# Eight-core transformer block: coefficient chain, order and width of the last output pieces, placement of late transposes and idle-time products

**Profile.** The page is one execution under the profiler, slowest core; times in us unless marked ns, Lnnn a source line. Parts: engine busy times, 40 slices in busy tenths (PEclk is TensorE's granted clock), DMA queues, the critical chain, the costliest instruction groups (busy, mean ns, idle before and its releaser), DMA issues.

```text
span 3103.8 us, 56106 instructions; the slowest of 8 cores (3078.3 to 3103.8 us)
## 1 busy us (share of the span) xinstructions
PE 2963.5 (95%) x21094; PEld 2007.9 (65%) x21094; DVE 2020.7 (65%) x3196; ACT 1074.7 (35%) x1763; POOL 411.1 (13%) x780
## 2 busy tenths in 40 slices
PE   4999999998899999999999999999999999999995
PEld 3888888744344444444444444478888888888883
DVE  8788888734466531344444444477777799798886
ACT  5777777654461100122222222212121213222222
POOL 0111111200001111111111111111111111111110
PEclk8999999999998999999999999999999999999997
DMA  8999999999886789788988999889999887999886
GB/s 253 141 158 156 161 153 159 148 125 159 220 247 123 125 130 153 130 144 145 142 140 138 150 153 156 140 267 209 221 232 217 206 290 194 226 247 253 228 265 236
DMA packets 160645, 569.54 MB, mean 183 GB/s; under 512 B 19153, under 2 KB 45297, under 8 KB 152562
## 3 DMA queue, kind: packets, MB, share of 16 engines
q0 software_dynamic: 101760, 414.34, 73.7%
q1 hardware_dynamic: 50986, 139.64, 14.1%
q10 hardware_dynamic: 7632, 11.97, 2.0%
HBM read 773.58 MB, written 132.14 MB: 292 GB/s over the span
## 4 chain that ended last, share of the span: by engine, by line
PE 82%; DMA 9%; DVE 5%; issue 2%; ACT 1%; DVEq 0%; SPq 0%; ACTq 0%; POOL 0%; POOLq 0%
PE ps L828 29%; PE ps L1068 27%; PE ps L930 13%; PE ps L995 3%; PE ps L1039 2%; DMA pool<-downbf 2%; DMA pool<-projw 1%; DMA pool<-wconv 1%; PE ps L760 1%; DMA moesp<-pool 1%; PE ps L817 1%; PE ps L748 1%; DMA pool<-xpad 1%; DMA pool<-wq 1%; DVE pool L1424 1%
## 5 line engine op out<-in xcount | busy, mean ns | idle before, releaser
L1068 PE MATMUL ps<-pool 128*128 128x256 bf16 x8960 | 981.7, 273 | 18.8 <-DVE pool L1788 18.7
L1068 PEld LDWEIGHTS ps<-pool 128*128 128x128 bf16 x8960 | 875.0, 98 | 125.5 <-issue 24.0
L828 PE MATMUL ps<-pool 128*128 128x512 bf16 x4368 | 944.0, 379 | 1.5 <-DVE pool L1659 0.8
L828 PEld LDWEIGHTS ps<-pool 128*128 128x128 bf16 x4368 | 427.0, 98 | 517.5 <-issue 4.1
L930 PE MATMUL ps<-pool 128*128 128x256 bf16 x4608 | 504.1, 273 | 5.8 <-DVE pool L1483 3.9
L930 PEld LDWEIGHTS ps<-pool 128*128 128x128 bf16 x4608 | 450.4, 98 | 59.5 <-issue 7.4
L1782 DVE TENSOR_TENSOR pool<-pool 128x1024 bf16<-128x1024 bf16 x320 | 220.4, 689 | 180.0 <-PE ps L1068 129.4
L1281 ACT ACTIVATE pool<-ps 128x512 f32<-128x512 f32 x156 | 93.0, 597 | 529.4 <-PE ps L828 380.3
L710 POOL DMA_DIRECT2D pool<-downbf x260 | 137.2, 528 | 687.8 <-PE ps L1068 630.2
L1788 DVE TENSOR_TENSOR pool<-pool 128x1024 bf16<-128x1024 bf16 x320 | 218.6, 683 | 0.4
L1286 ACT ACTIVATE ps<-ps 128x512 f32<-128x512 f32 x128 | 74.5, 582 | 304.7 <-DVE ps L1704 123.3
(11 more groups left out here) (238 smaller groups left out, 2918.0 us busy)
## 6 DMA issues: line engine op xcount, KB each, us to landing
pool<-downbf POOLq DMA_DIRECT2D x260, 512.0 KB, 7.8
pool<-wconv POOLq DMA_DIRECT2D x144, 512.0 KB, 11.7
pool<-upw POOLq DMA_DIRECT2D x128, 512.0 KB, 10.5
downbf<-downw POOLq DMA_DIRECT2D x118, 512.0 KB, 12.5
pool<-xpad SPq DMA_DIRECT2D x15, 2048.0 KB, 10.4
pool<-downw POOLq DMA_DIRECT2D x60, 512.0 KB, 8.9
pool<-fc1w POOLq DMA_DIRECT2D x32, 512.0 KB, 9.7
x2sp<-pool SPq DMA_DIRECT2D x8, 2048.0 KB, 9.2
```

The costliest lines, as they stand in the source:

```text
L828: it = te.matmul(pbf[pair_bank(j, i)], w[:, k * 128 : (k + 1) * 128], x[:, k * 512 : (k + 1) * 512], start=(k == 0), stop=(k == 15))
L1068: it = te.matmul(pbf[down_bank(f, i)][:, p * 256 : (p + 1) * 256], dfm7[:, 2 * gr + a, fi, p * 128 : (p + 1) * 128], b[:, a, bi], start=(g ...
```

**Starting point.**

| | us |
|---|---|
| median of 3 runs | 3188.46 |
| lowest, highest run | 3109.63, 3472.59 |
| profiled execution | 3104.86 |
| its span (slowest core, core 3) | 3103.8 |
| spans of the 8 cores | 3078.3 to 3103.8 |
| PE busy | 2963.5 (95%) |
| DVE busy | 2020.7 (65%) |
| ACT busy | 1074.7 (35%) |
| PE's share of the chain that ended last | 82% |

**Task.**

```python
# x: (2, 4096, 4096) float32
x = x + layernorm(attn(layernorm(x)))    # conv of width 3, 16 heads in blocks of 128, proj_w
x = x + layernorm(ffn(layernorm(x)))
# ffn(t):
#   h      = relu(t @ up_w) ** 2;              shared = h @ down_w
#   moe    = (t @ fc1_w) @ expert_w * sum(top2(t @ gate_w))
#   routed = moe @ fc2_w
#   return layernorm(shared + routed, ln_gamma, ln_beta)
# then the residual's layernorm once more:
#   ffn_out = layernorm(ffn(...))
```

**Patch.** Five things are changed. (1) `coefs_a` to `coefs_d` reach the same coefficients in fewer dependent steps; instructions that need not be waited for go through `tick` instead of `step`, and one part of the variance is formed early, in the up stage. (2) In the last stage the diagonal products of a piece come first and the outer product last. (3) The output is cut into 10 pieces, the first two and the last two 1024 columns wide and the others 2048, instead of 8 pieces of 2048. (4) Between the last down product and the four small transposes TensorE runs 44 products of 128x512 whose result nobody reads, in groups of 8, 12, 16 and 8, each behind a semaphore of the coefficient work. (5) The transposes of the last two tiles are put between halves of the fc1 heads, and the second four gate products ahead of the wait for all evictions.

```diff
 CVT = CVT_PRE + KEPT
+TAIL = ((0, 0, 1024), (0, 1024, 1024), (0, 2048, 2048), (1, 0, 2048), (1, 2048, 2048), (2, 0, 2048), (2, 2048, 2048),
+        (3, 0, 2048), (3, 2048, 1024), (3, 3072, 1024))
 FC1_HEAD = ((0, 0), (1, 0), (0, 1), (1, 1))
...
         sy.dma_start(x2f[3], dx2sp[7]).then_inc(x2l[3], 16)
-        for c in range(8):
-            t, pc = c // 2, c % 2
+        for c, (t, c0, w) in enumerate(TAIL):
             sy.wait_ge(sem["to"], c + 1)
-            sy.dma_start(dout[(4 + t) * 128 : (5 + t) * 128, pc * 2048 : (pc + 1) * 2048],
-                         x2f[t][:, pc * 2048 : (pc + 1) * 2048]).then_inc(sem["od"], 16)
+            sy.dma_start(dout[(4 + t) * 128 : (5 + t) * 128, c0 : c0 + w], x2f[t][:, c0 : c0 + w]).then_inc(
+                sem["od"], 16)
         for i in range(2):
             sy.wait_ge(fo[i], 128)
-        sy.wait_ge(sem["od"], 128)
+        sy.wait_ge(sem["od"], 16 * len(TAIL))
...
-    def pe_fc1_head(te, p):
+    def pe_fc1_head(te, p, kh):
         m, h = FC1_HEAD[p]
-        for kh in range(2):
-            loaded(te, 2 * m + kh)
-            for j in range(16):
-                k = kh * 16 + j
-                it = te.matmul(pbf[4 + p % 4], wslot[slot_of(2 * m + kh)][:, j * 128 : (j + 1) * 128],
-                               t2T[h][:, k * 512 : (k + 1) * 512], start=(k == 0), stop=(k == DC - 1))
-        it.then_inc(sem["m1"], 1)
+        loaded(te, 2 * m + kh)
+        for j in range(16):
+            k = kh * 16 + j
+            it = te.matmul(pbf[4 + p % 4], wslot[slot_of(2 * m + kh)][:, j * 128 : (j + 1) * 128],
+                           t2T[h][:, k * 512 : (k + 1) * 512], start=(k == 0), stop=(k == DC - 1))
+        if kh == 1:
+            it.then_inc(sem["m1"], 1)
...
             pe_gate(te, t)
-        for g in range(4):
-            pe_t2_group(te, 6, g)
+        pe_t2_group(te, 6, 0)
+        pe_t2_group(te, 6, 1)
         te.wait_ge(sem["pev"], 40)
         te.wait_ge(sem["pea"], 24)
-        pe_fc1_head(te, 0)
-        pe_fc1_head(te, 1)
-        for g in range(4):
-            pe_t2_group(te, 7, g)
+        pe_fc1_head(te, 0, 0)
+        pe_t2_group(te, 6, 2)
+        pe_t2_group(te, 6, 3)
+        pe_fc1_head(te, 0, 1)
+        pe_fc1_head(te, 1, 0)
+        pe_t2_group(te, 7, 0)
+        pe_t2_group(te, 7, 1)
+        pe_fc1_head(te, 1, 1)
+        pe_t2_group(te, 7, 2)
+        pe_t2_group(te, 7, 3)
+        for t in range(4, 8):
+            pe_gate(te, t)
         te.wait_ge(sem["tgv"], 16)
         te.wait_ge(sem["tga"], 16)
-        for t in range(4, 8):
-            pe_gate(te, t)
-        pe_fc1_head(te, 2)
-        pe_fc1_head(te, 3)
+        for p in range(2, 4):
+            for kh in range(2):
+                pe_fc1_head(te, p, kh)
         for j in range(GF):
...
                         it.then_inc(sem["bg"], 1)
+        te.wait_ge(sem["cpy"], 7 * 16)
+        for ready, n in (("da", 8), ("du", 12), ("cva", 16), ("cvb", 8)):
+            if ready == "da":
+                te.wait_ge(sem["da"], 60)
+            elif ready == "du":
+                te.wait_ge(sem["du"], 64)
+            else:
+                te.wait_ge(sem[ready], 2)
+            for _ in range(n):
+                te.matmul(pbf[0].rearrange("p (a c) -> p a c", a=4), id_bf, id_bf.unsqueeze(1).broadcast_to([128, 4, 128]),
+                          start=True, stop=True)
         te.wait_ge(sem["tc"], 1)
...
         it.then_inc(sem["tr2"], 1)
-        te.wait_ge(sem["gb4"], 32)
-        te.wait_ge(sem["trw"], 1)
-        for c in range(8):
-            t, pc = c // 2, c % 2
+        te.wait_ge(sem["ut"], 32)
+        for c, (t, c0, w) in enumerate(TAIL):
             if c >= 2:
                 te.wait_ge(sem["to"], c - 1)
-            for j in range(4):
-                cs = slice(pc * 2048 + j * 512, pc * 2048 + (j + 1) * 512)
-                te.matmul(pbf[4 * (c % 2) + j], crow[:, t * 128 : (t + 1) * 128], gb4[:, cs],
-                          start=True, stop=False)
             for h in range(2):
-                if pc == 0:
+                if c0 == 0:
                     te.wait_ge(sem["tw"], 2 * t + h + 1)
-                if c == 0 and h == 0:
-                    te.wait_ge(sem["ut"], 32)
-                for j in range(4):
-                    it = te.matmul(pbf[4 * (c % 2) + j], udiag[:, t, h], utail[:, 4 * pc + j, t],
-                                   start=False, stop=(h == 1))
+                for j in range(w // 512):
+                    te.matmul(pbf[4 * (c % 2) + j], udiag[:, t, h], utail[:, c0 // 512 + j, t],
+                              start=(h == 0), stop=False)
+            if c == 0:
+                te.wait_ge(sem["gb4"], 32)
+                te.wait_ge(sem["trw"], 1)
+            for j in range(w // 512):
+                it = te.matmul(pbf[4 * (c % 2) + j], crow[:, t * 128 : (t + 1) * 128],
+                               gb4[:, c0 + j * 512 : c0 + (j + 1) * 512], start=False, stop=True)
             it.then_inc(sem["tq"], 1)
...
             se.wait_ge(sem["cvb"], ps + 1)
-            se.activation(cf[4], cf[3], AF.Ln, bias=EPS, scale=1.0).then_inc(sem["ach"], 1)
+            se.activation(cf[4], cf[3], AF.Ln, bias=gstat[:, 5:6], scale=1.0).then_inc(sem["ach"], 1)
             se.wait_ge(sem["ach"], ach.up())
...
+        def tick(ins):
+            ins.then_inc(sem["vch"], 1)
+            vch.up()
+
         def step(ins):
...
                 ve.wait_ge(sem["gsp"], 1)
-                ve.tensor_copy(gstat[:, 0:5], pbf[0][:, 0:5])
+                step(ve.tensor_copy(gstat[:, 0:5], pbf[0][:, 0:5]))
+                step(ve.tensor_scalar(gstat[:, 6:7], bm, bm, None, ALU.mult))
+                step(ve.scalar_tensor_tensor(gstat[:, 5:6], b2m, EPS, gstat[:, 6:7], ALU.add, ALU.subtract))
             blocks_rest(j)
...
             ve.wait_ge(sem["pd"], FB * (ps + 1))
+            mean, sq1, ug = csum[:, 0], csum[:, 1], csum[:, 4]
             step(ve.reduce_sum(csum, part, axis=AX.X))
-            s1, s2, u1, u2, ug, ub = (csum[:, i] for i in range(6))
-            step(ve.tensor_scalar(cf[0], s1, 1.0 / D, None, ALU.mult))
-            step(ve.tensor_tensor(cf[8], cf[0], cf[0], ALU.mult))
-            ve.scalar_tensor_tensor(cf[1], s2, 1.0 / D, cf[8], ALU.mult, ALU.subtract).then_inc(sem["cva"], 1)
+            step(ve.tensor_scalar(csum, csum, 1.0 / D, None, ALU.mult))
+            tick(ve.tensor_tensor(cf[8], mean, mean, ALU.mult))
+            tick(ve.scalar_tensor_tensor(cf[9], mean, gm, csum[:, 2], ALU.mult, ALU.subtract))
+            tick(ve.scalar_tensor_tensor(cf[11], mean, gbm_, csum[:, 5], ALU.mult, ALU.subtract))
+            step(ve.tensor_tensor(cf[10], mean, ug, ALU.mult))
+            ve.tensor_tensor(cf[1], sq1, cf[8], ALU.subtract).then_inc(sem["cva"], 1)
...
-            s1, s2, u1, u2, ug, ub = (csum[:, i] for i in range(6))
-            step(ve.tensor_scalar(cf[9], cf[0], gm, None, ALU.mult))
-            step(ve.scalar_tensor_tensor(cf[9], u1, 1.0 / D, cf[9], ALU.mult, ALU.subtract))
-            step(ve.tensor_tensor(cf[10], cf[0], ug, ALU.mult))
-            step(ve.scalar_tensor_tensor(cf[10], cf[10], -2.0, u2, ALU.mult, ALU.add))
-            step(ve.tensor_scalar(cf[11], cf[8], g2m, None, ALU.mult))
-            step(ve.scalar_tensor_tensor(cf[10], cf[10], 1.0 / D, cf[11], ALU.mult, ALU.add))
-            step(ve.tensor_scalar(cf[11], cf[0], gbm_, None, ALU.mult))
-            step(ve.scalar_tensor_tensor(cf[11], ub, 1.0 / D, cf[11], ALU.mult, ALU.subtract))
+            tick(ve.scalar_tensor_tensor(cf[10], cf[10], -2.0, csum[:, 3], ALU.mult, ALU.add))
+            tick(ve.tensor_tensor(cf[0], cf[9], cf[9], ALU.mult))
+            step(ve.scalar_tensor_tensor(cf[11], cf[9], bm, cf[11], ALU.mult, ALU.subtract))
+            step(ve.scalar_tensor_tensor(cf[10], cf[8], g2m, cf[10], ALU.mult, ALU.add))
+            step(ve.tensor_tensor(cf[10], cf[10], cf[0], ALU.subtract))
...
             ve.wait_ge(sem["cra"], ps + 1)
-            step(ve.tensor_tensor(cf[9], cf[9], cf[2], ALU.mult))
-            step(ve.tensor_scalar(cf[9], cf[9], bm, None, ALU.add))
             step(ve.tensor_tensor(cf[10], cf[10], cf[2], ALU.mult))
             step(ve.scalar_tensor_tensor(cf[10], cf[11], 2.0, cf[10], ALU.mult, ALU.add))
-            step(ve.tensor_tensor(cf[10], cf[10], cf[2], ALU.mult))
-            step(ve.tensor_tensor(cf[11], cf[9], cf[9], ALU.mult))
-            step(ve.tensor_scalar(cf[10], cf[10], b2m, None, ALU.add))
-            ve.tensor_tensor(cf[3], cf[10], cf[11], ALU.subtract).then_inc(sem["cvb"], 1)
+            ve.tensor_tensor(cf[3], cf[10], cf[2], ALU.mult).then_inc(sem["cvb"], 1)
+            tick(ve.tensor_tensor(cf[9], cf[9], cf[2], ALU.mult))
+            step(ve.tensor_tensor(cf[0], csum[:, 0], cf[2], ALU.mult))
...
             ve.wait_ge(sem["crb"], ps + 1)
-            step(ve.tensor_tensor(cf[5], cf[2], cf[4], ALU.mult))
-            step(ve.scalar_tensor_tensor(cf[6], cf[5], -1.0, cf[0], ALU.mult, ALU.mult))
```

(17 more changed lines are left out.)

**After the run.** Faster: a run takes 0.57% less time than it did.

The changed kernel took 3091.41 us (median of 4 runs, 3087.22 to 3093.35). Four runs of the kernel before, taken beside them, have a median of 3151.84 us, but that contains disturbed executions, and all ratios here, and the medians under the experiments, are of undisturbed runs alone. The ratio is 0.9943, 95% interval 0.9925 to 0.9962. That is some 18 us less (12 to 23), within 2% but clear of the measurement.

The account below looks back on a forecast made before the run. TensorE was taken to bound nearly the whole kernel, with gains only at its waits or low clock: fc1 and the last 45 us. 3104.9 - 3.5 (fc1) - 11 (end) = 3090 us, given as 3091, range 3078 to 3165.

Parts of the forecast that it names:

- same: Whole kernel: time differs by at most 2% from the kernel before; chance 0.81, against faster 0.15 and slower 0.04.
- the range up to 3165 us: Whole kernel: range 3078 to 3165 us, reaching up because runs of the kernel before spread far, median 3188.
- fc1: 3.5 us predicted: At fc1: head products and earlier tiles' gates fill TensorE waits of 2.23 and 1.26 us, about 3.5 us less.
- What follows passes it on: Stages behind fc1: bound by TensorE, so the 3.5 us saved at fc1 shorten the whole kernel.
- Coefficients: 3 us predicted: Behind the last reduction: some 26 dependent steps of 0.29 us each become about 15, 3 us less than 7.5.
- The end: 11 us predicted: Last stage: 10 us from an earlier, faster output, plus about 1 us from the half-wide last store.
- with TensorE kept busy: Output: busy TensorE, diagonal products first and a half-width first piece start the first eviction some 4 us after the coefficients.
- its way to slower: Unread products fail to hold the clock; with all pieces at low clock, 96 products take 41 us, end near 3118.
- Pieces: 96 products in 22 us predicted: Output: at full clock, 0.23 us each, the 96 products need about 22 us.
- The forecast end near 3089 us: Output: the last eviction ends near 3089 us instead of 3099.8, 10 us less.
- the 1 us forecast for it: End of the output: the half-wide last store gives about 1 us more, although stores already use 0.92 of the DMA engines.

**Why the prediction was wrong, and met the time by errors that cancel.**

The measured gain is 13 to 18 us of some 3100 us, and its main cause is the new order at fc1: that part alone gave a ratio of 0.9965 (0.9935 to 0.9994) and shortened the stage there (first gate product to last head product, mean of the cores) from 50.4 to 42.8 us. The rest comes from the end, 3 to 5 us. These stages add up to 10 to 13 us; where a gain beyond 13 us would lie was not found. That the predicted 3091 us and the measured 3091.41 us agree is luck: a term that was too small and one that was too large cancel in part, and absolute times differ by several us between executions. With almost no change there, the stretch between fc1 and the last reduction took from 2065 to 2072 us, mean of the cores, in seven profiles: of the kernel before, of the changed one (two) and of four partial or varied changes.

- **What would come of it.** The prediction's sum had 14.5 us less, 0.5%, and it gave 0.81 to "same", a difference within 2%, and 0.15 to a faster kernel. The difference is within 2%, but as a forecast of no clear difference "same" failed: the kernel is faster, clear of the measurement (0.9943, interval 0.9925 to 0.9962; again 0.9957, 0.9943 to 0.9971). The step that failed is the reason given for the range up to 3165 us and for chances of more than 2%: it took the spread of three runs, 3109.63 to 3472.59 us, for the uncertainty, while the comparison has an interval of 0.2% to either side and the four runs of the changed kernel lie within 6.1 us.
- **fc1: 3.5 us predicted, 7 us measured.** The prediction added up two waits of TensorE, 2.23 and 1.26 us, and by the windows the idle time did shrink by 3.2 us. This step failed in size: it put the low clock at nothing here, although it named the clock at fc1 as a place to gain. Before, the granted clock fell behind the gate products and stayed at 0.51 from 933 to 943 us, with 2.5 us of idle time inside; head products ran at half rate until then. With head products right behind the first transposes the low stretch is under 4 us. Most of the other half of the gain is this: busy time times the missing share of the clock, summed over the windows behind the gates, went from 5.9 to 3.3 us (an estimate). It was to be seen before: 64 head products took 16 us, where at 0.22 us each they need 14 us.
- **What follows passes it on.** This step held. The prediction let the gain at fc1 pass through the stages behind it, and with fc1 alone reordered the whole kernel was faster by more than its uncertainty (0.9965, upper end 0.9994).
- **Coefficients: 3 us predicted, 2.8 us measured** (7.5 to 4.7 us). The prediction took some 11 dependent steps fewer at 0.29 us each, the spacing of the old chain, and that was enough.
- **The end: 11 us predicted, 3 to 5 us measured.** The step that failed is "with TensorE kept busy", by which the first eviction was to start 4 us after the coefficients; on core 3 it started 7.0 us after them. The 44 products whose result nobody reads stand in four groups, each behind a semaphore, with 4.25 and 4.42 us of idle time between the later ones. The clock was low in the stretch where the last 24 of them ran (0.50 from 3048 to 3054 us), they took 8.08 us, and the transposes, behind them in TensorE's own order, started 3.9 us after their data was ready. With 80 such products in one run, without a gap, all of them ran at full clock in all cores. But 24 were too many as well: at 0.22 us each they would still have ended some 1.2 us after the data (an estimate). The prediction had the low clock of these products as its way to slower, yet left it out of its sum. As that way it priced it too high, with all pieces at the low clock: in the kernel before, the clock was back by the third piece, whose four products of 4 rows took 1.03 us where those of the second took 1.88 us. From the last reduction to the end the kernel took 42.9 us before and 39.2 us with the change (mean of the cores), and 40.6 us with the change but without the unread products: these buy full clock for the output with a delay that eats most of it. With 80 of them in one run five cores needed 36.7 to 37.8 us, but three lost the clock anyway behind the 1.9 us of waiting that follows the last of the 80, and took 40.1 to 45.1 us. The order of the products in a piece and the width of the pieces were not tried alone.
- **Pieces: 96 products in 22 us predicted; 24.1 us from the first product (3056.97) to the end of the last.** Of the difference 1.10 us is a wait for PSUM ahead of the last piece: the products of the narrow piece before it take about 1.6 us, the eviction of the full-width piece that still held the banks takes 2.35 us. The forecast end near 3089 us also lacks the last eviction: by the prediction's own terms the last product ends there, and the eviction takes another 1.28 us. The half-wide last store brought about half of the 1 us forecast for it: on core 3 the span ends 3.5 us after the last eviction ends, instead of 4.0 us.

The Trainium skill, page "TensorE: Matmul & The Clock Gate", section "What's actually happening", has the throttled clock as the default state, which activity releases. The trace agrees: behind 4 us in which TensorE was busy for 0.23 us the clock was at 0.50 for 6 us, and it was full again 5.6 us after the unread products began. The section "HAM oscillation — how this bites in real kernels" of that page of the Trainium skill describes short bursts that each begin at the low clock because of the waits between them. The last 24 unread products are such a burst: behind 4.42 us of waiting they began 0.43 us apart. The 12 ahead of them agree only in part: behind 4.25 us of waiting the first four began 0.22 us apart, at full clock, and the clock fell while they ran.

**What to carry to other kernels.**

Where TensorE waits near the border of two stages, look at the granted clock behind it as well (here for 10 us): at fc1 the clock was worth nearly as much as the waits. Products that only keep the clock must stay off the path: here they held up the transposes behind them by 3.9 us, and in groups with gaps of over 4 us most of the last 36 ran at the very clock that they were to prevent. How far single executions spread does not tell what a comparison can resolve: a gain of half a per cent was clear of the measurement here, although three runs lay as far apart as 3109.63 and 3472.59 us.

**What was not expected of the hardware.**

- The clock fell behind products of 8 columns that left TensorE busy by the profile: 4.00 us busy of 4 at clock 1.00 while the gates ran, then 0.51 for 10 us (0.57 for 4 us after the change). Behind the second gates it was low again, 0.65 before and 0.72 after the change, over 6 us.
- Busy time and clock did not go together at the end of the changed kernel: behind 4.25 us of idle time the clock was 0.57 over 4 us in which TensorE was busy throughout, and 0.92 over the next 4 us, in which it was busy for 0.23 us.
- The clock took differently long to come back. Behind 20 us of idle time the output products, diagonal or of 4 rows, ran at 0.50 for over 9 us before it rose (core 1 of the changed kernel without the unread products), and for 13 us in one core when 80 unread products in one run had ended 1.9 us ahead of the transposes; in the changed kernel it was back 5.6 us after the last 24 unread products began. What makes the difference was not tried.
